# Two layer-norm passes of a cross-attention moved from GpSimd to VectorE

**Profile.** The page is one execution under the profiler, slowest core; times in us unless marked ns, Lnnn a source line. Parts: engine busy times, 40 slices in busy tenths (PEclk is TensorE's granted clock), DMA queues, the critical chain, the costliest instruction groups (busy, mean ns, idle before and its releaser), DMA issues.

```text
span 1357.8 us, 22499 instructions
## 1 busy us (share of the span) xinstructions
PE 1230.3 (91%) x7682; PEld 864.5 (64%) x7682; DVE 566.6 (42%) x1414; ACT 645.3 (48%) x1629; POOL 377.6 (28%) x411
## 2 busy tenths in 40 slices
PE   7997889999738999976899999999999999999987
PEld 3554678888725666653466666766776666766665
DVE  1223521011015655533555555555545555455432
ACT  3332353434215666652455555555555545555442
POOL 2000500000053433203444333443334424342210
PEclk9999899999959999997899999999999999999999
DMA  5030739999440000000000000010010000000000
GB/s 169 16 104 0 256 92 330 329 311 331 168 157 16 9 10 1 2 2 18 1 1 1 1 1 2 0 47 1 1 48 32 1 9 1 8 8 9 1 9 23
DMA packets 57806, 85.82 MB, mean 63 GB/s; under 512 B 7485, under 2 KB 45713, under 8 KB 57713
## 3 DMA queue, kind: packets, MB, share of 16 engines
q1 hardware_dynamic: 55072, 77.41, 16.9%
q0 software_dynamic: 2640, 7.21, 1.5%
HBM read 74.38 MB, written 10.22 MB: 62 GB/s over the span
## 4 chain that ended last, share of the span: by engine, by line
PE 39%; issue 10%; POOL 3%; ACT 1%; DVE 1%; POOLq 0%; ACTq 0%; DVEq 0%; PEldq 0%
PE l_bank L1549 9%; PE l_bank L1609 9%; PE l_bank L1619 7%; PE l_bank L1570 3%; PE l_ps_o L1530 3%; PE l_ps_s L1503 3%; PE l_ps_t L1517 3%; PE l_ps_t L1562 2%; POOL l_R L1889 2%; POOL l_prob L1880 1%; PE l_bank L1594 1%; PE l_bank L1588 1%; ACT l_prob L1740 1%; POOL l_R L1902 0%; ACT l_probT L1747 0%
## 5 line engine op out<-in xcount | busy, mean ns | idle before, releaser
L1880 POOL TENSOR_TENSOR l_prob<-l_prob,l_rsum 128x768 f32<-128x768 f32 x64 | 94.0, 1469 | 412.1 <-DVE l_rsum L1966 412.1
L1549 PE MATMUL l_bank<-wqkv,l_hT 128*128 128x512 f32 x384 | 191.5, 625 | 3.8 <-ACT l_hT L1727 3.8
L1609 PE MATMUL l_bank<-l_centred,w 128*128 128x256 f32 (+1 forms) x704 | 161.1, 382 | 1.4 <-ACT l_centred L1793 1.4
L1740 ACT ACTIVATE l_prob<-l_prob,l_peak 128x128 f32<-128x128 f32 (+1 forms) x256 | 114.1, 448 | 73.7 <-DVE l_peak L1959 73.6
L1609 PEld LDWEIGHTS l_bank<-l_centred,w 128*128 128x128 f32 (+1 forms) x704 | 129.0, 188 | 21.2 <-issue 4.5
L1959 DVE CUSTOM_DVE_ANT_0 l_prob<-l_ps_s,l_mask 128x128 f32<-128x128 f32 (+1 forms) x256 | 75.9, 351 | 97.9 <-PE l_ps_s L1503 97.9
L1549 PEld LDWEIGHTS l_bank<-wqkv,l_hT 128*128 128x128 f32 x384 | 69.0, 195 | 72.5 <-issue 71.8
L1259 DVE TENSOR_REDUCE h_spaced<-h_ps_s 128x2 f32<-128x512 f32 x128 | 79.5, 685 | 47.7 <-PE h_ps_s L1006 46.7
L1619 PE MATMUL l_bank<-l_hid,w 128*128 128x256 f32 (+1 forms) x384 | 96.0, 395 | 0.7 <-DVE l_hid L2013 0.7
L1889 POOL TENSOR_TENSOR l_R<-l_AB 128x256 f32<-128x256 f32 x128 | 89.4, 724 | 11.3 <-DVE l_AB L1979 11.3
L643 PE MATMUL m_ps_h<-m_xt,m_w 128*128 128x128 f32 x736 | 87.3, 277 | 5.4 <-ACT m_hid L715 3.4
(11 more groups left out here) (205 smaller groups left out, 2021.5 us busy)
## 6 DMA issues: line engine op xcount, KB each, us to landing
m_w<-W SPq DMA_DIRECT2D x46, 1024.0 KB, 7.6
wqkv<-F_wqkv SPq DMA_DIRECT2D x2, 1536.0 KB, 6.4
sorted_x<-a_zeros SPq DMA_DIRECT2D x1, 2944.0 KB, 12.0
m_b<-b SPq DMA_DIRECT2D x23, 128.0 KB, 8.5
m_xr<-sorted_x SPq DMA_DIRECT2D x23, 128.0 KB, 5.9
sorted_y<-m_y POOLq DMA_DIRECT2D x23, 128.0 KB, 6.1
w<-F_w SPq DMA_DIRECT2D x2, 1386.0 KB, 8.9
a_ctx<-ctxT SPq DMA_DIRECT2D x4, 512.0 KB, 4.5
```

The lines of the kernel that those rows point to most:

```text
L1549: mm = nc.tensor.matmul(ps("qkv"[n] + str(t), unit)[:], hT[:, c, t * P:(t + 1) * P], wqkv[:, c, n * INNER:(n + 1) * INNER], start=(c == 0) ...
L1609: mm = nc.tensor.matmul(to[0:m, n * S:(n + 1) * S], w1[:, c, start:start + m], centred[:, c, :], start=(c == 0), stop=(c == C - 1))
L1740: op = nc.scalar.activation(part, part, ACT.Exp, scale=-1.0, bias=peak[g % 2][:, e, w:w + 1], accum_out=sums[g % 2][:, e, w:w + 1])
L1880: nc.gpsimd.tensor_tensor(blocks, blocks, spread(rsum[g % 2][:, :, 1:4], P, 3), ALU.mult).then_inc(prob_done.sem, 1)
```

**Old kernel.**

| what | value |
|---|---|
| median of three runs (lowest to highest) | 1359.2 us (1356.38 to 1360.29) |
| the profiled execution, its span | 1359.6 us, 1357.8 us |
| TensorE busy in the span, 7682 matmuls | 1230.3 us (91%) |
| VectorE busy | 566.6 us (42%) |
| ScalarE busy | 645.3 us (48%) |
| GpSimd busy | 377.6 us (28%) |
| the moved passes on GpSimd: 16 for each norm | 1220 and 1221 ns each (medians) |

**Computes.**

```python
def _layernorm(x, axis=-1, eps=1e-05):
    m = jnp.mean(x, axis=axis, keepdims=True)
    v = jnp.var(x, axis=axis, keepdims=True)
    return (x - m) / jnp.sqrt(v + eps)
...
x = x + jnp.tanh(g_xattn[1]) * _L1_xattn_ref(_layernorm(x, axis=-1), ctx_1024, L1_xattn_Wq, L1_xattn_Wkv, L1_xattn_Wp, L1_xattn_bp, L1_xattn_ln_g, L1_xattn_ln_b)
x = x + jnp.tanh(g_ffn[1]) * _L1_ffn_ref(_layernorm(x, axis=-1), L1_ffn_wqkv, L1_ffn_q_scale, L1_ffn_k_scale, L1_ffn_wo, L1_ffn_ln_g, L1_ffn_ln_b, L1_ffn_w1, L1_ffn_b1, L1_ffn_w2, L1_ffn_b2)
```

**Patch.**

`normalise_x` and `normalise_y`, two `tensor_scalar` instructions per unit each, leave GpSimd's list and stand in VectorE's: `normalise_x(i + 2)` in tick 1 of slot i, behind the maxima of the next step's scores (`peaks`) and ahead of `add_output(i - 1)`; `normalise_y(i - 1)` in tick 2, behind `peaks` and ahead of `finish_chunk`. GpSimd keeps the addition of the bias, which has a semaphore of its own now (`biased`). The counts of the statistics of x join the count `x_made`, and TensorE and ScalarE wait for the same events as before.

```diff
--- before.py
+++ after.py
@@ -851,11 +851,12 @@
 
         ones_set = st.enter_context(nc.semaphore("h_ones_set"))
         rows_in = [st.enter_context(nc.semaphore(f"h_rows_in{i}")) for i in range(2)]
-        x_turned, x_made, x_normed = count("x_turned", 1), count("x_made", 1), count("x_normed", 2)
-        x_averaged, y_averaged, x_rstd_done, y_rstd_done = (count(n, 2) for n in (
-            "x_averaged", "y_averaged", "x_rstd_done", "y_rstd_done"))
+        x_turned, x_normed = count("x_turned", 1), count("x_normed", 1)
+        x_made, y_averaged, x_rstd_done, y_rstd_done = (count(n, k) for n, k in (
+            ("x_made", 3), ("y_averaged", 2), ("x_rstd_done", 2), ("y_rstd_done", 2)))
         n_turned, n_copied, q_ready, q_held, q_squared, q_summed, q_scaled = (count(n, 1) for n in (
             "n_turned", "n_copied", "q_ready", "q_held", "q_squared", "q_summed", "q_scaled"))
+        biased = count("biased", 1)
         q_rstd, q_turned, q_copied = count("q_rstd", 2), count("q_turned", ST), count("q_copied", ST)
         s_ready, peaked, t_ready, exp_done = (count(n, N) for n in ("s_ready", "peaked", "t_ready", "exp_done"))
         low_turned, low_copied = count("low_turned", 1), count("low_copied", 1)
@@ -895,7 +896,7 @@
 
             @block.gpsimd
             def _(pool):
-                start_ahead(pool, [x_normed, y_normed, q_squared, q_scaled])
+                start_ahead(pool, [biased, q_squared, q_scaled])
 
                 def gather(unit):
                     pool.wait_ge(x_made.sem, x_made.at(unit - 2, 1))
@@ -905,23 +906,9 @@
                             taken[unit % 2][:, t, :], None, sh["sorted_y"],
                             bass.IndirectOffsetOnAxis(ap=sh["slot"][:, n:n + 1], axis=0)).then_inc(rows_in[unit % 2], 16)
 
-                def normalise_x(unit):
-                    pool.wait_ge(x_rstd_done.sem, x_rstd_done.at(unit, 2))
-                    pool.wait_ge(n_turned.sem, n_turned.at(unit - 1, 1))
-                    for t in range(ST):
-                        op = nc.gpsimd.tensor_scalar(moved[0][:, t, :], tokens(unit)[:, t, :], x_mv[:, t, 0:1], x_rstd[:, t:t + 1],
-                                                     ALU.subtract, ALU.mult)
-                    op.then_inc(x_normed.sem, 1)
+                def add_bias(unit):
                     pool.wait_ge(x_normed.sem, x_normed.at(unit, 1))
-                    nc.gpsimd.tensor_tensor(tokens(unit), tokens(unit), spread(bias[:], ST, 1), ALU.add).then_inc(x_normed.sem, 1)
-
-                def normalise_y(unit):
-                    pool.wait_ge(y_rstd_done.sem, y_rstd_done.at(unit, 2))
-                    pool.wait_ge(y_turned.sem, y_turned.at(unit - 1, 1))
-                    for t in range(ST):
-                        op = nc.gpsimd.tensor_scalar(moved[1][:, t, :], tokens(unit)[:, t, :], y_mv[:, t, 0:1], y_rstd[:, t:t + 1],
-                                                     ALU.subtract, ALU.mult)
-                    op.then_inc(y_normed.sem, 1)
+                    nc.gpsimd.tensor_tensor(tokens(unit), tokens(unit), spread(bias[:], ST, 1), ALU.add).then_inc(biased.sem, 1)
 
                 def square_heads(unit):
                     pool.wait_ge(q_held.sem, q_held.at(unit, 1))
@@ -945,9 +932,7 @@
                         square_heads(i + 1)
                         scale_heads(i + 1)
                     if is_unit(i + 2):
-                        normalise_x(i + 2)
-                    if is_unit(i - 1):
-                        normalise_y(i - 1)
+                        add_bias(i + 2)
                     if is_unit(i + 5):
                         gather(i + 5)
 
@@ -1160,7 +1145,7 @@
                                          bias=cols[:, 3:4]).then_inc(low_copied.sem, 1)
 
                 def deviate_x(unit):
-                    act.wait_ge(x_averaged.sem, x_averaged.at(unit, 2))
+                    act.wait_ge(x_made.sem, x_made.at(unit, 3))
                     nc.scalar.activation(x_log[:], x_mv[:, :, 1], ACT.Ln, bias=sh["eps"][:]).then_inc(x_rstd_done.sem, 1)
                     act.wait_ge(x_rstd_done.sem, x_rstd_done.at(unit, 1))
                     act.wait_ge(x_normed.sem, x_normed.at(unit - 1, 1))
@@ -1249,7 +1234,7 @@
 
             @block.vector
             def _(dve):
-                start_ahead(dve, [x_made, x_averaged, q_summed, peaked, o_done, added, y_averaged])
+                start_ahead(dve, [x_normed, y_normed, x_made, q_summed, peaked, o_done, added, y_averaged])
                 tanh = sh["tanh"]
 
                 def peaks(g):
@@ -1274,11 +1259,11 @@
                     nc.vector.scalar_tensor_tensor(tokens(unit), taken[unit % 2][:], tanh[:, 1:2], tiled(ps_s[0][:]),
                                                    ALU.mult, ALU.add).then_inc(x_made.sem, 1)
 
-                def average(unit, of, stats, mv, averaged):
+                def average(unit, of, stats, mv, averaged, stated):
                     for t in range(ST):
                         op = nc.vector.bn_stats(stats[:, t, :], of[:, t, :])
                     op.then_inc(averaged.sem, 1)
-                    dve.wait_ge(averaged.sem, averaged.at(unit, 1))
+                    dve.wait_ge(averaged.sem, averaged.at(unit, stated))
                     for t in range(ST):
                         op = nc.vector.bn_aggr(mv[:, t, :], stats[:, t, :])
                     op.then_inc(averaged.sem, 1)
@@ -1286,12 +1271,28 @@
                 def average_x(unit):
                     dve.wait_ge(x_made.sem, x_made.at(unit, 1))
                     dve.wait_ge(x_normed.sem, x_normed.at(unit - 1, 1))
-                    average(unit, tokens(unit), x_stats, x_mv, x_averaged)
+                    average(unit, tokens(unit), x_stats, x_mv, x_made, 2)
 
                 def average_y(unit):
                     dve.wait_ge(added.sem, added.at(unit, 1))
                     dve.wait_ge(y_normed.sem, y_normed.at(unit - 1, 1))
-                    average(unit, tokens(unit), y_stats, y_mv, y_averaged)
+                    average(unit, tokens(unit), y_stats, y_mv, y_averaged, 1)
+
+                def normalise_x(unit):
+                    dve.wait_ge(x_rstd_done.sem, x_rstd_done.at(unit, 2))
+                    dve.wait_ge(n_turned.sem, n_turned.at(unit - 1, 1))
+                    for t in range(ST):
+                        op = nc.vector.tensor_scalar(moved[0][:, t, :], tokens(unit)[:, t, :], x_mv[:, t, 0:1], x_rstd[:, t:t + 1],
+                                                     ALU.subtract, ALU.mult)
+                    op.then_inc(x_normed.sem, 1)
+
+                def normalise_y(unit):
+                    dve.wait_ge(y_rstd_done.sem, y_rstd_done.at(unit, 2))
+                    dve.wait_ge(y_turned.sem, y_turned.at(unit - 1, 1))
+                    for t in range(ST):
+                        op = nc.vector.tensor_scalar(moved[1][:, t, :], tokens(unit)[:, t, :], y_mv[:, t, 0:1], y_rstd[:, t:t + 1],
+                                                     ALU.subtract, ALU.mult)
+                    op.then_inc(y_normed.sem, 1)
 
                 def sum_heads(unit):
                     dve.wait_ge(q_squared.sem, q_squared.at(unit, 1))
@@ -1300,7 +1301,7 @@
 
                 def add_output(unit):
                     dve.wait_ge(out_ready.sem, out_ready.at(unit, 1))
-                    dve.wait_ge(x_normed.sem, x_normed.at(unit, 2))
+                    dve.wait_ge(biased.sem, biased.at(unit, 1))
                     nc.vector.tensor_tensor(tokens(unit), tiled(ps_s[0][:]), tokens(unit), ALU.add).then_inc(added.sem, 1)
 
                 def slot(i):
@@ -1313,9 +1314,13 @@
                             sum_heads(i + 1)
                         if p == 0 and is_unit(i - 1):
                             finish_chunk(i - 1, 1)
+                        if p == 1 and is_unit(i + 2):
+                            normalise_x(i + 2)
                         if p == 1 and is_unit(i - 1):
                             add_output(i - 1)
                             average_y(i - 1)
+                        if p == 2 and is_unit(i - 1):
+                            normalise_y(i - 1)
                         if p == 2 and is_unit(i):
                             finish_chunk(i, 0)
                         if p == 3 and is_unit(i + 3):
```

**After the run.** The edit hardly moved the run time (-0.32%).

| | before | after |
|---|---|---|
| median of ten runs (lowest to highest) | 1359.06 us (1356.09 to 1360.29) | 1354.38 us (1350.24 to 1356.25) |
| ratio of the two, 95% interval | | 0.9968 [0.9957, 0.9979], that is 2.9 to 5.8 us less |
| the profiled execution, its span | 1359.6 us, 1357.8 us | 1352.93 us, 1351.2 us |

The change makes the kernel about 4.4 us faster by the ratio; the medians lie 4.7 us apart. The first part of the page after, busy time of each engine with its share of the span, shows that the work has only changed places: VectorE has 10.5 us and 32 instructions more than before, GpSimd 39.2 us and 32 instructions less, TensorE is the same within 0.5 us.

A forecast was written before the change was run, and what follows sets the result against it. TensorE was taken to bound the kernel nearly everywhere, but a chain through all engines while the cross-attention fills and drains. Savings of 5.7 us less 1.5 us cost give about 4.2 us less: 1355.0 us, range 1351.8 to 1358.8.

The forecast's parts named there:

- First link: Stage start, unit 0: VectorE would end the pass near 385.5 instead of GpSimd's 388.2, saving 2.7 us.
- Second link: Stage start, unit 1: TensorE waits 1.3 us for the pass, and about 1.2 us of that goes.
- End: Stage end: the pass of unit 7, 2.42 us on GpSimd with nothing beside it, would end about 1.8 us earlier.
- Cost in the middle: Tick 1, slots 1 to 5: normalise_x ahead of add_output delays TensorE's next scores about 0.3 us each, 1.5 us together.
- The pair: Two tensor_scalar instructions of one pass on VectorE, estimated at 0.6 to 0.65 us against GpSimd's 2.4 us.
- Second norm's pass in tick 2: Tick 2: the second pass falls into VectorE's wait for the values and costs nothing.
- The lighter GpSimd: GpSimd, relieved of the passes: frees nothing that anyone waits for, so no gain.
- the forecast's named risk: Stage start and end: granted clock changes at another moment; with overshoot could end at 1364 us; slower by over 0.3%: 0.06.

**Why the prediction was right.**

The prediction was 1355.0 us, a gain of about 4.2 us; measured were 1354.38 us and a ratio of 0.9968 [0.9957, 0.9979].

The forecast's mechanism holds: the gain comes where the cross-attention stage fills and drains, and the full slots in between pay a little back. The main cause is the shorter chain at those edges: of sixteen layer-norm passes (two norms, eight units, two instructions each) three, those of units 0 and 1 of the first norm and of unit 7 of the second, each stood alone on a chain through all engines. With these three alone on VectorE the kernel took 1350.75 us against 1359.32 us, and the traced stage was 5.92 us shorter, all but 0.05 us of it before the first attended unit (19.32 to 15.65 us) and behind the last deviation (4.57 to 2.37 us). With all other passes on VectorE and these three on GpSimd it took 1361.53 us, 0.4 to 4.6 us more than before: the rest of the change only costs.

Point by point:

- *First link, the pass of unit 0 at the start, forecast 2.7 us:* the way from the reciprocal deviation (ScalarE) to TensorE's turn, its transposes of the normalised tokens, went from 3.48 to 1.02 us, 2.46 us. GpSimd had been issuing a gather before it could begin, and then took 2.45 us; VectorE was idle and began at once. The forecast was slightly high, since this first pair took 0.93 us and not 0.62.
- *Second link, the pass of unit 1, forecast 1.2 us:* TensorE had waited 1.30 us for it and no longer does; the way from the turn of unit 0 to the first scores went from 15.84 to 14.62 us, 1.22 us.
- *End, the pass of unit 7, forecast 1.8 us:* from the last deviation to the turn it was 2.58 us before and is 0.83 us now, 1.75 us. A further 0.46 us, which the forecast did not have, came from the turn itself: behind 4.94 us of idle time TensorE did it at the low level of its clock (1.11 us), behind 3.19 us of idle time at the high one (0.65 us). All three traces with this pass on VectorE have it fast, and all three with it on GpSimd have it slow.
- *Cost in the middle, where a pass now stands ahead of `add_output`, on which TensorE's next scores wait, forecast 0.3 us in each of five slots:* 1.04 us in all, 0.21 us in each. The pair took 0.73 us and not 0.62, but the pass begins about 0.08 us before the instruction ahead of it ends, and `add_output` likewise, so `add_output` came only 0.25 us later behind the maxima (0.57 us instead of 0.32), and TensorE's next scores 0.22 us later.
- *Second norm's pass in tick 2, forecast free:* so it is. In the kernel with all but the three edge passes moved, two of its passes stood on VectorE in the stretch of units 6 and 7, which took 59.75 us, before 59.76 us.
- *The lighter GpSimd, forecast worthless:* so it is. Its busy time fell by 39.2 us, and the stretch of units 1 to 5, where 24.5 us of that lie, became 1.04 us longer.

By the traces these terms add up to 4.84 us and not 4.2: the cost was forecast 0.46 us too high, the first link 0.24 us too high, and the 0.46 us of the last turn were missing. The measured interval, 2.9 to 5.8 us, is too wide to tell 4.2 from 4.84, so that the forecast lies within a microsecond of the median is in part luck.

The clock was the forecast's named risk. It moved, but in no fixed direction: the stretch of the first attended unit took 25.33 us before and 22.88 us after, but 25.27 us with only the three edge passes moved, the kernel with the largest gain, and 26.27 us with the others moved. The Trainium skill's page "TensorE: Matmul & The Clock Gate", section "What's actually happening", says that the slow clock is the default and activity releases it, and that the number of slow matmuls at a start differs between runs of one kernel. The first agrees with the turns of the start, which took 1.12 and 1.11 us behind 12.27 and 9.17 us of idle time, against 0.66 us in the middle of the stage; the second no run here can show, since there is one trace of each kernel.

One thing stays open. Both traced kernels with all passes on VectorE, the changed one and the same with extra matmuls at the stage's start, show one group of scores of 1.79 and 1.69 us instead of 1.15 us near the end of the stage, where the granted clock fell to about 0.6 for some 4 us; this makes the stretch of units 6 and 7 1.48 us longer. None of the four other traces has it, though the kernel with all but the three edge passes moved runs the same passes on VectorE in this stretch, and the one with only the edge passes moved has the same short start. Whether the change brings it on, or two executions happened to have it, was not tried. The measured gain is too uncertain to tell: 4.84 us without it and 3.36 us with it both lie between 2.9 and 5.8 us.

**What to carry to other kernels.**

A pass that nobody waits for in full slots can still stand alone on the chain when a pipeline fills and drains; price it there, once per link, and price what it displaces in the full slots, once per slot. Here three passes of sixteen carried the gain of 5.9 us in the traced stage, and the rest gave 1.04 us back, because the engine with the faster instruction had only 0.32 to 0.35 us free ahead of an instruction that TensorE waits for. So place a pass by unit, where the loop is unrolled: on the fast engine at the edges, on the idle one in the middle. The kernel built that way took 1350.75 us and the full move 1354.38 us, each measured against the kernel before and not against each other; by the traces some 1 us of that gap is the cost in the middle.

**What the runs showed of the hardware.**

The groups of VectorE after (count, busy us, mean ns) set the moved passes beside the statistics of the same width and beside two instructions with one scalar:

```profile
L1264 DVE BATCH_NORM_STATS2 h_x_stats<-rows 128x6 f32<-128x256 f32 x16 | 6.0, 418 | 0.3
...
L1285 DVE TENSOR_SCALAR h_moved<-rows,h_x_mv,h_x_rstd 128x256 f32<-128x256 f32 x16 | 6.0, 418 | 0.6 <-ACT h_x_rstd L1152 0.6
...
L1293 DVE TENSOR_SCALAR h_moved<-rows,h_y_mv,h_y_rstd 128x256 f32<-128x256 f32 x16 | 5.9, 409 | 0.8 <-ACT h_y_rstd L1159 0.6
...
L424 DVE TENSOR_SCALAR head_wp<-head_wp,tanh_gates 128x512 f32<-128x512 f32 x1 | 0.5, 481 | 0.0
...
L423 DVE TENSOR_SCALAR head_bias<-head_bias,tanh_gates 128x256 f32<-128x256 f32 x1 | 0.3, 346 | 0.0
```

With one scalar per partition 256 elements more cost 135 ns (346 to 481 ns), that is about two elements in a nanosecond; the moved pass with two scalars per partition takes 409 to 418 ns for 256 elements, like the statistics, where the forecast had taken 343 ns from the instruction with one scalar; this is what mis-sized the pair. The Trainium skill's page "VectorE: DVE Perf Modes", section "Mode 2×_2P — use both read ports for one tensor", has fp32 `tensor_scalar` in SBUF at two elements a cycle. The instructions with one scalar agree if a cycle is about a nanosecond, which no run here shows; the moved pass is slower than they are, and no run here shows why.

GpSimd took 1220 ns for the same instruction, three times VectorE's 405 to 409 ns (all medians). The Trainium skill's page "GPSIMD Engine Reference", section "4.1 Engine selection", puts GpSimd about two times behind VectorE for two inputs and calls it "roughly line-rate" for one. If that means level with VectorE, this trace does not agree: the pass has one input tensor.

The first moved instruction took 602 ns and the median one 405 ns; GpSimd was issuing a gather at that time (384.30 to 385.25). All three traces with this pass on VectorE have it (601 to 604 ns). Whether the two are linked was not tried; the statistics that ran under another gather's issue, at 389.15, took their usual 0.75 us for two.
